# A new order of the groups of work on the five engines of a two-layer transformer kernel

## The diff under test

The five tables are replaced by others that hold the same groups. No instruction, size or buffer is changed; the rotation of the PSUM banks and the semaphore counts are worked out from the tables. `a:b:c` is group a with its indices: for xT the layer and the batch, for so the batch and the part.

```diff
--- before.py
+++ after.py
@@ -54,58 +54,58 @@
 
 
 PE_ORDER = table("""
-xT:0:0 pk:0 pq:0 xT:0:1 pk:1 pq:1 tok:0 kv:0:0 xT:0:2 kv:0:1 pk:2 pq:2 xT:0:3 pk:3 pq:3 kv:1:0 kv:1:1 S:0 S:1
-S:2 S:3 S:4 S:5 kv:2:0 S:6 S:7 mT:0 S:8 S:9 kv:2:1 S:10 T:0:0 S:11 T:0:1 T:1:0 T:1:1 S:12 mT:1 AV:0 T:2:0 T:2:1
-S:13 AV:1 S:14 T:3:0 T:3:1 hT:0 AV:2 S:15 T:4:0 S:16 AV:3 T:4:1 S:17 T:5:0 hT:1 T:5:1 T:6:0 S:18 S:19 mT:2 AV:4
-T:6:1 S:20 oT:0 T:7:0 S:21 wo0:0 T:7:1 AV:5 T:8:0 S:22 T:8:1 AV:6 T:9:0 hT:2 T:9:1 S:23 xT:1:0 AV:7 gate:0
-T:10:0 T:10:1 AV:8 T:11:0 hT:3 yk:0 mT:3 AV:9 tok:1 oT:1 lg:0 T:11:1 wo0:1 kv:3:0 hT:4 pte:0 T:12:0 AV:10 xT:1:1
-T:12:1 T:13:0 T:13:1 gate:1 AV:11 U:0 yk:1 hT:5 val:0 oT:2 lg:1 T:14:0 T:14:1 wo0:2 kv:3:1 pte:1 AV:12 U:1
-xT:1:2 val:1 xT:2:0 T:15:0 T:15:1 gate:2 q:0 yk:2 AV:13 sc:0 AV:14 hT:6 sc:1 AV:15 lg:2 hT:7 sc:2 oT:3 tp:0
-xT:2:1 sc:3 av1:0 wo0:3 q:1 tp:1 pte:2 sc:4 xT:1:3 U:2 gate:3 av1:1 tp:2 yk:3 val:2 tp:3 lg:3 sc:5 av1:2 av1:3
-tp:4 pte:3 wo1:0 U:3 sc:6 xT:2:2 sc:7 av1:4 val:3 q:2 tp:5 xT:3:0 sc:8 av1:5 tp:6 sc:9 r1:0 tp:7 sc:10 av1:6
-av1:7 xT:2:3 tp:8 q:3 tp:9 sc:11 sc:12 tp:10 wo1:1 sc:13 av1:8 av1:9 tp:11 sc:14 av1:10 av1:11 tp:12 sc:15 wo1:2
-tp:13 av1:12 xT:3:1 tp:14 r1:1 av1:13 xT:3:2 tp:15 av1:14 av1:15 r1:2 hid:0 wo1:3 hid:1 eo:0 eo:1 xT:3:3 hid:2
-r1:3 hid:3 eo:2 eo:3 hid:4 hid:5 eo:4 eo:5 hid:6 hid:7 eo:6 eo:7
+xT:0:0 pk:0 pq:0 xT:0:1 tok:0 pk:1 pq:1 kv:0:0 xT:0:2 kv:0:1 pk:2 pq:2 xT:0:3 pk:3 pq:3 kv:1:0 kv:1:1 S:0 S:1
+tok:1 S:2 S:3 S:4 S:5 kv:2:0 mT:0 S:6 S:7 S:8 kv:2:1 S:9 T:0:0 S:10 T:0:1 S:11 T:1:0 T:1:1 T:2:0 AV:0 T:2:1 S:12
+mT:1 S:13 S:14 AV:1 T:3:0 S:15 hT:0 S:16 T:3:1 AV:2 S:17 T:4:0 T:4:1 AV:3 T:5:0 S:18 S:19 mT:2 T:5:1 S:20 hT:1
+AV:4 oT:0 T:6:0 S:21 T:6:1 wo0:0 T:7:0 AV:5 S:22 T:7:1 T:8:0 AV:6 hT:2 T:8:1 T:9:0 S:23 xT:1:0 AV:7 gate:0 T:9:1
+T:10:0 T:10:1 AV:8 hT:3 yk:0 mT:3 T:11:0 AV:9 oT:1 T:11:1 lg:0 wo0:1 kv:3:0 hT:4 pte:0 T:12:0 T:12:1 AV:10
+xT:1:1 U:0 T:13:0 gate:1 AV:11 val:0 hT:5 yk:1 oT:2 T:13:1 T:14:0 lg:1 wo0:2 kv:3:1 T:14:1 AV:12 AV:13 pte:1
+xT:1:2 U:1 T:15:0 xT:2:0 val:1 gate:2 q:0 yk:2 T:15:1 sc:0 sc:1 lg:2 hT:6 AV:14 AV:15 sc:2 hT:7 tp:0 sc:3 xT:2:1
+pte:2 oT:3 q:1 wo0:3 av1:0 tp:1 U:2 sc:4 xT:1:3 av1:1 gate:3 val:2 tp:2 tp:3 yk:3 sc:5 av1:2 lg:3 sc:6 av1:3
+tp:4 wo1:0 pte:3 sc:7 U:3 xT:2:2 q:2 xT:3:0 val:3 tp:5 tp:6 sc:8 sc:9 tp:7 r1:0 av1:4 av1:5 sc:10 av1:6 av1:7
+tp:8 sc:11 xT:2:3 tp:9 q:3 wo1:1 tp:10 sc:12 sc:13 tp:11 av1:8 av1:9 sc:14 av1:10 av1:11 tp:12 sc:15 xT:3:1
+tp:13 wo1:2 hid:0 r1:1 av1:12 av1:13 xT:3:2 hid:1 tp:14 r1:2 tp:15 av1:14 av1:15 wo1:3 eo:0 eo:1 xT:3:3 hid:2
+r1:3 hid:3 eo:2 hid:4 eo:3 hid:5 eo:4 eo:5 hid:6 hid:7 eo:6 eo:7
 """)
 
 ACT_ORDER = table("""
-xTc:0:0 v0c:0 hi:0 xTc:0:1 hi:1 tokc:0 v0c:1 cst kvc:0:0 xTc:0:2 kvc:0:1 v0c:2 hi:2 xTc:0:3 hi:3 kvc:1:0 v0c:3
-kvc:1:1 kvc:2:0 MTc:0 kvc:2:1 e0:0:0 e0:0:1 e0:1:0 e0:1:1 MTc:1 e0:2:0 e0:2:1 ho:0 e0:3:0 e0:3:1 e0:4:0 ho:1
-e0:4:1 e0:5:0 e0:5:1 e0:6:0 MTc:2 e0:6:1 oTc:0 e0:7:0 e0:7:1 ho:2 e0:8:0 e0:8:1 e0:9:0 e0:9:1 xTc:1:0 ho:3
-e0:10:0 e0:10:1 e0:11:0 mkc:0 MTc:3 oTc:1 tokc:1 e0:11:1 ete:0 ho:4 kvc:3:0 e0:12:0 ptec:0 xTc:1:1 e0:12:1
-e0:13:0 ho:5 e0:13:1 mkc:1 exp0:0 oTc:2 ete:1 log0:0 e0:14:0 e0:14:1 ptec:1 kvc:3:1 xTc:1:2 exp0:1 xTc:2:0
-e0:15:0 e0:15:1 log0:1 qc:0 mkc:2 ho:6 e1:0 ho:7 e1:1 ete:2 oTc:3 pta:0 xTc:2:1 e1:2 e1:3 qc:1 ptec:2 pta:1
-xTc:1:3 e1:4 pta:2 mkc:3 exp0:2 ot:0 pta:3 ete:3 log0:2 ot:1 e1:5 ptec:3 pta:4 xTc:2:2 e1:6 e1:7 exp0:3 qc:2
-pta:5 xTc:3:0 log0:3 e1:8 pta:6 ot:2 pta:7 e1:9 xTc:2:3 e1:10 pta:8 qc:3 ot:3 pta:9 e1:11 e1:12 pta:10 ot:4
-pta:11 e1:13 ot:5 e1:14 pta:12 e1:15 pta:13 xTc:3:1 pta:14 ot:6 pta:15 xTc:3:2 ot:7 gelu:0 gelu:1 xTc:3:3 gelu:2
-gelu:3 gelu:4 gelu:5 gelu:6 gelu:7
+xTc:0:0 hi:0 v0c:0 xTc:0:1 hi:1 tokc:0 kvc:0:0 v0c:1 xTc:0:2 kvc:0:1 xTc:0:3 hi:2 v0c:2 hi:3 v0c:3 kvc:1:0 cst
+kvc:1:1 tokc:1 kvc:2:0 MTc:0 kvc:2:1 e0:0:0 e0:0:1 e0:1:0 e0:1:1 e0:2:0 e0:2:1 MTc:1 ho:0 e0:3:0 e0:3:1 e0:4:0
+e0:4:1 ho:1 e0:5:0 MTc:2 e0:5:1 oTc:0 e0:6:0 e0:6:1 e0:7:0 ho:2 e0:7:1 e0:8:0 e0:8:1 xTc:1:0 e0:9:0 ho:3 e0:9:1
+e0:10:0 e0:10:1 mkc:0 MTc:3 e0:11:0 oTc:1 e0:11:1 ete:0 ho:4 kvc:3:0 ptec:0 e0:12:0 xTc:1:1 e0:12:1 ho:5 e0:13:0
+exp0:0 mkc:1 oTc:2 e0:13:1 log0:0 ete:1 e0:14:0 kvc:3:1 e0:14:1 ho:6 ptec:1 xTc:1:2 xTc:2:0 e0:15:0 exp0:1 qc:0
+mkc:2 e0:15:1 log0:1 e1:0 e1:1 ho:7 ete:2 e1:2 pta:0 xTc:2:1 oTc:3 e1:3 ptec:2 qc:1 pta:1 xTc:1:3 e1:4 exp0:2
+pta:2 mkc:3 ot:0 log0:2 pta:3 e1:5 ete:3 ot:1 e1:6 pta:4 ptec:3 xTc:2:2 e1:7 qc:2 exp0:3 pta:5 xTc:3:0 pta:6
+log0:3 e1:8 pta:7 ot:2 e1:9 e1:10 pta:8 xTc:2:3 ot:3 e1:11 qc:3 pta:9 pta:10 e1:12 pta:11 ot:4 e1:13 e1:14 ot:5
+xTc:3:1 pta:12 pta:13 e1:15 gelu:0 xTc:3:2 ot:6 pta:14 pta:15 ot:7 gelu:1 xTc:3:3 gelu:2 gelu:3 gelu:4 gelu:5
+gelu:6 gelu:7
 """)
 
 DVE_ORDER = table("""
-st:0:0 ln:0:0 st:0:1 ln:0:1 st:0:2 st:0:3 sres:0 mid:0 lo:0 ln:0:2 sres:1 mid:1 lo:1 ln:0:3 sres:2 mid:2 lo:2
-sres:3 mid:3 lo:3 mx:0 mx:1 mx:2 mx:3 mx:4 mx:5 mparts:0 mx:6 mx:7 mx:8 mx:9 mx:10 mx:11 mparts:1 mx:12 mx:13
-mx:14 hn:0 mx:15 mx:16 mx:17 mparts:2 hn:1 mx:18 mx:19 mx:20 mx:21 awo0:0 mx:22 ln:1:0 hn:2 mx:23 gat:0 mparts:3
-hn:3 ym:0 smx:0 awo0:1 nrm:0 hn:4 ln:1:1 gat:1 um:0 hn:5 ym:1 smx:1 awo0:2 nrm:1 add0:0 ln:1:2 um:1 ln:2:0 gat:2
-add0:1 nm:0 hn:6 ym:2 nm:1 rc:0 smx:2 ln:2:1 hn:7 nm:2 nrm:2 rc:1 ptd:0 nm:3 rc:2 awo0:3 ln:1:3 rc:3 ptd:1 nm:4
-um:2 gat:3 rc:4 ptd:2 ym:3 ptd:3 smx:3 nm:5 nrm:3 add0:2 ptd:4 ln:2:2 awo1:0 nm:6 rc:5 um:3 nm:7 rc:6 rc:7
-ln:3:0 ptd:5 nm:8 add0:3 ptd:6 nm:9 rl:0 rc:8 ptd:7 ln:2:3 nm:10 rc:9 rc:10 ptd:8 ptd:9 nm:11 nm:12 rc:11 awo1:1
-nm:13 rc:12 ptd:10 ridx:0 ptd:11 ln:3:1 rwk:0 nm:14 rc:13 ptd:12 nm:15 rc:14 awo1:2 ptd:13 rc:15 ln:3:2 rl:1
-ptd:14 ptd:15 ridx:1 rl:2 awo1:3 base:0 rwk:1 ridx:2 ln:3:3 fin:0 fin:1 rl:3 base:1 ridx:3 fin:2 out:0 rwk:2
-fin:3 base:2 fin:4 rwk:3 fin:5 out:1 base:3 fin:6 out:2 fin:7 out:3
+st:0:0 st:0:1 ln:0:0 ln:0:1 st:0:2 sres:0 mid:0 lo:0 ln:0:2 sres:1 mid:1 st:0:3 lo:1 ln:0:3 sres:2 sres:3 mid:2
+mid:3 lo:2 lo:3 mx:0 mx:1 mx:2 mx:3 mx:4 mx:5 mparts:0 mx:6 mx:7 mx:8 mx:9 mx:10 mx:11 mparts:1 mx:12 mx:13
+mx:14 mx:15 mx:16 mx:17 hn:0 mparts:2 mx:18 mx:19 hn:1 mx:20 mx:21 awo0:0 mx:22 ln:1:0 hn:2 mx:23 gat:0 mparts:3
+hn:3 ym:0 smx:0 awo0:1 nrm:0 hn:4 ln:1:1 um:0 gat:1 hn:5 ym:1 smx:1 awo0:2 add0:0 nrm:1 ln:1:2 ln:2:0 um:1 gat:2
+ym:2 nm:0 nm:1 hn:6 smx:2 rc:0 add0:1 nm:2 hn:7 rc:1 ln:2:1 nrm:2 ptd:0 nm:3 rc:2 awo0:3 ptd:1 ln:1:3 rc:3 nm:4
+um:2 gat:3 ptd:2 ptd:3 rc:4 ym:3 nm:5 add0:2 smx:3 nm:6 ln:2:2 rc:5 nrm:3 ptd:4 awo1:0 nm:7 rc:6 um:3 ln:3:0
+rc:7 ptd:5 ptd:6 nm:8 add0:3 nm:9 rc:8 ptd:7 nm:10 rc:9 ln:2:3 rl:0 ptd:8 rc:10 nm:11 ridx:0 rc:11 ptd:9 ptd:10
+nm:12 awo1:1 nm:13 rc:12 ptd:11 nm:14 rc:13 ln:3:1 ptd:12 nm:15 ptd:13 rc:14 awo1:2 rl:1 ln:3:2 rwk:0 rc:15
+ridx:1 base:0 ptd:14 ptd:15 rl:2 ridx:2 awo1:3 rwk:1 fin:0 ln:3:3 fin:1 rl:3 rwk:2 ridx:3 out:0 base:1 base:2
+fin:2 fin:3 fin:4 out:1 rwk:3 fin:5 base:3 fin:6 out:2 fin:7 out:3
 """)
 
 POOL_ORDER = table("""
-vaset rstd:0:0 rstd:0:1 rstd:0:2 rstd:0:3 mask:0 mask:1 vecp mask:2 mask:3 bias:0:0 mask:4 mask:5 mask:6
-rstd:1:0 mask:7 bias:0:1 mask:8 mask:9 mask:10 mask:11 rstd:1:1 mask:12 bias:0:2 mask:13 pexp:0 ws:0 rstd:1:2
-rstd:2:0 pexp:1 bias:0:3 ws:1 mask:14 mask:15 rstd:2:1 norm:0 norm:1 rstd:1:3 norm:2 norm:3 norm:4 pexp:2
-bias:1:0 ws:2 bias:1:1 rstd:2:2 rstd:3:0 norm:5 norm:6 pexp:3 ws:3 norm:7 rstd:2:3 bias:1:2 norm:8 norm:9
-norm:10 r1b:0 norm:11 rstd:3:1 norm:12 r1c:0 bias:1:3 norm:13 norm:14 rstd:3:2 norm:15 r1b:1 r1b:2 r1c:1
-rstd:3:3 r1b:3 bias:2:0 bias:2:1 rstd:4:0 r1c:2 rstd:4:1 bias:2:2 bias:2:3 r1c:3 rstd:4:2 rstd:4:3
+vaset rstd:0:0 rstd:0:1 rstd:0:2 rstd:0:3 mask:0 vecp mask:1 bias:0:0 mask:2 mask:3 mask:4 mask:5 bias:0:1
+mask:6 rstd:1:0 mask:7 mask:8 mask:9 mask:10 bias:0:2 mask:11 rstd:1:1 mask:12 bias:0:3 pexp:0 ws:0 mask:13
+rstd:1:2 rstd:2:0 bias:1:0 pexp:1 mask:14 ws:1 mask:15 norm:0 rstd:2:1 bias:1:1 norm:1 norm:2 rstd:1:3 norm:3
+pexp:2 ws:2 norm:4 rstd:2:2 bias:1:2 norm:5 rstd:3:0 norm:6 norm:7 pexp:3 ws:3 rstd:2:3 norm:8 norm:9 r1b:0
+bias:2:0 norm:10 r1c:0 norm:11 rstd:3:1 norm:12 norm:13 bias:1:3 norm:14 rstd:3:2 r1b:1 norm:15 r1b:2 bias:2:1
+r1c:1 rstd:3:3 r1c:2 r1b:3 rstd:4:0 rstd:4:1 r1c:3 rstd:4:2 bias:2:2 bias:2:3 rstd:4:3
 """)
 
 SP_ORDER = table("""
-x:0 x:1 c:0 w0 x:2 c:1 w1:1 w1:2 c:2 so:0:0 so:0:1 so:0:2 so:1:0 so:1:1 so:1:2 si:0 so:2:0 so:2:1 so:2:2 si:1
-wo:0 one si:2 shift:0 so:3:0 so:3:1 vec so:3:2 wo:1 w1:0 shift:1 si:3 shift:2 shift:3 w12:0 w12:1 w12:2 w12:3
+x:0 x:1 w0 c:0 x:2 c:1 w1:1 w1:2 c:2 so:0:0 so:0:1 so:0:2 so:1:0 so:1:1 si:0 so:1:2 wo:0 so:2:0 vec si:1 so:2:1
+so:2:2 so:3:0 one so:3:1 so:3:2 shift:0 si:2 si:3 shift:1 shift:2 shift:3 w1:0 wo:1 w12:0 w12:1 w12:2 w12:3
 outd:0 outd:1 outd:2 outd:3
 """)
```

## What the kernel has to compute

```python
x = x + tanh(g_xattn[0]) * L0_xattn(layernorm(x), ctx, ctx, ...)   # 16 heads of 8, masked j < i
x = x + tanh(g_ffn[0])   * L0_ffn(layernorm(x), ...)               # 6 experts, top 1, rank 16, exp/log
x = x + tanh(g_xattn[1]) * L1_xattn(layernorm(x), ctx, ...)        # 8 heads of 64
x = x + tanh(g_ffn[1])   * L1_ffn(layernorm(x), ...)               # router on the mean, top 2 of 8 experts

# L0_xattn: softmax(where(keep, (q Wq)(k Wk)^T / sqrt(8), -inf)) (v Wv + b_v), then Wo + b_o
# L0_ffn:   gates from top 1 of x w_gate; tokens = A B; softmax(x tokens^T / sqrt(C)) val;
#           out = log(sum_e exp(delta) * gate)
# L1_ffn:   rw = softmax(mean(x) Wr + br); for the two best experts of the batch
#           gelu(x W1 + b1) W2 + b2, weighted; then layernorm with gamma and beta
```

## Baseline

| what | value |
|---|---|
| time, median of 3 runs | 204.18 us (203.66 to 204.18) |
| the profiled execution: its time, its span | 204.24 us, 202.2 us |
| TensorE matmuls busy | 181.8 us (90%) |
| VectorE busy | 142.5 us (70%) |
| ScalarE busy | 122.7 us (61%) |
| GpSimd busy | 105.4 us (52%) |
| granted TensorE clock | 1.0 of full speed |

### Profiler output for the unedited kernel

How to read it: one execution, slowest core, us unless ns; L and a number is a source line. 1 busy time by engine, 2 the same in 40 slices (tenths; PEclk the granted TensorE clock), 3 DMA queues, 4 the chain that set the end, 5 groups by cost and what they waited for, 6 DMA issues and landing times.

```text
span 202.2 us, 4352 instructions
## 1 busy us (share of the span) xinstructions
PE 181.8 (90%) x1516; PEld 128.4 (64%) x1516; DVE 142.5 (70%) x361; ACT 122.7 (61%) x313; POOL 105.4 (52%) x153
## 2 busy tenths in 40 slices
PE   0799789799999999999898999999999899999990
PEld 0588244254456857465675877667867679998980
DVE  1684499877996465678878585795798755857744
ACT  0665402777687795676795568788776737255250
POOL 7420000275457446594555938896695955095302
PEclk9999999999999999999999999999999999999999
DMA  5968994854000000000000000000006107347101
GB/s 97 342 188 228 284 206 104 243 132 63 8 5 0 3 3 0 0 3 0 3 0 3 0 3 0 0 3 0 0 2 181 58 3 233 110 130 200 60 26 52
DMA packets 14744, 15.04 MB, mean 74 GB/s; under 512 B 1695, under 2 KB 12164, under 8 KB 14724
## 3 DMA queue, kind: packets, MB, share of 16 engines
q1 hardware_dynamic: 13676, 14.28, 26.4%
q10 hardware_dynamic: 1048, 0.50, 1.1%
HBM read 10.98 MB, written 3.67 MB: 72 GB/s over the span
## 4 chain that ended last, share of the span: by engine, by line
PE 60%; DVE 19%; DMA 5%; ACT 4%; SPq 3%; POOL 3%; issue 3%; POOLq 0%; DVEq 0%; ACTq 0%
PE PS L1319 7%; PE PS L1329 7%; DVE MX L754 6%; PE PS L1135 6%; PE PS L1258 6%; PE PS L1287 5%; PE PS L1271 4%; DMA POOLED<-qk_scr 3%; ACT POOLED L650 3%; PE PS L1092 3%; PE PS L1299 3%; DVE XH L722 3%; DVE NM L857 2%; SPq L352 2%; DMA W<-in_w 2%
## 5 line engine op out<-in xcount | busy, mean ns | idle before, releaser
L458 POOL TENSOR_TENSOR POOLED<-POOLED,RC 128x512 f32<-128x512 f32 x32 | 32.8, 1047 | 13.9 <-DVE RC L866 13.9
L650 ACT ACTIVATE POOLED<-PS,NM 128x256 f32<-128x256 f32 x64 | 29.4, 480 | 7.0 <-DVE NM L857 5.1
L754 DVE TENSOR_REDUCE MX<-PS 128x4 f32<-128x1024 f32 (+1 forms) x24 | 28.5, 1221 | 6.8 <-PE PS L1097 6.6
L447 POOL TENSOR_SCALAR_AFFINE_SELECT PT<-PT 128x512 f32<-128x512 f32 x16 | 10.2, 638 | 41.0 <-ACT PT L570 41.0
L570 ACT ACTIVATE PT<-PS 128x768 f32<-128x768 f32 x32 | 24.8, 809 | 4.8 <-PE PS L1116 4.7
L857 DVE TENSOR_REDUCE NM<-PS 128x4 f32<-128x1024 f32 x16 | 19.4, 1218 | 3.5 <-PE PS L1258 3.2
L722 DVE TENSOR_SCALAR XH<-X,MV,RS 128x128 f32<-128x128 f32 x32 | 15.8, 536 | 4.8 <-POOL RS L416 4.8
L681 ACT ACTIVATE POOLED<-PS,BI 128x256 f32<-128x256 f32 x32 | 12.6, 475 | 10.7 <-PE PS L1319 8.7
L1258 PE MATMUL PS<-KT,VA 64*128 64x256 f32 x128 | 17.9, 400 | 0.1
L415 POOL TENSOR_SCALAR VE<-MV 128x2 f32<-128x2 f32 x20 | 5.3, 267 | 24.2 <-DVE MV L707 12.9
L1271 PE MATMUL PS<-CST,POOLED 128*128 128x128 f32 x128 | 17.1, 276 | 0.1
(11 more groups left out here) (146 smaller groups left out, 383.1 us busy)
## 6 DMA issues: line engine op xcount, KB each, us to landing
POOLED<-in_w SPq DMA_DIRECT2D x8, 512.0 KB, 4.0
POOLED<-qk_scr SPq DMA_DIRECT2D x8, 384.0 KB, 6.0
qk_scr<-POOLED SPq DMA_DIRECT2D x8, 192.0 KB, 2.4
qk_scr<-POOLED SPq DMA_DIRECT2D x8, 128.0 KB, 2.2
W<-in_w SPq DMA_DIRECT2D x3, 256.0 KB, 5.8
BI<-in_bias SPq DMA_DIRECT2D x8, 66.0 KB, 3.7
qk_scr<-POOLED SPq DMA_DIRECT2D x8, 64.0 KB, 2.6
out_x<-X SPq DMA_DIRECT2D x4, 128.0 KB, 1.8
```

The costliest lines, as they stand in the source:

```text
L458: g_.tensor_tensor(pr, pr, RC1[:, n % 2, 2 * h:2 * h + 2].unsqueeze(2).to_broadcast([P, 2, S]), ALU.mult).then_inc(s_p1p, 1)
L650: last = a.activation(PR[n % 3][:, h, it, :], pair("sc", n)[:, h * 512 + it * S:h * 512 + (it + 1) * S], ACT.Exp, bias=NM1[:, n % 2, 2 * h ...
L754: v.tensor_reduce(MX0[:, b, it, :, hw * k:hw * (k + 1)], pair("S", n).rearrange("p (r h j) -> p r h j", r=2, h=hw), AXX, ALU.max, negate=T ...
```

## A guess before measuring

TensorE was taken to bound the kernel over most of its length. Terms 1.5 + 0.4 + 0.5 + 0.2 = 2.6 us, taken as 2.0 us for losses: 204.2 - 2.0 = 202.2 us, range 199.9 to 204.6 us.

## On the chip

Faster: a run takes 0.97% less time than it did.

The new order takes 202.2 us (median of 16 runs, 201.69 to 203.92) where the kernel before took 204.27 us (median of 16 runs, 203.66 to 205.52). The ratio is 0.9903 with a 95% interval of 0.9883 to 0.9923: 2.0 us faster, as a sum what was forecast. The way there was another.

The account below looks back on a forecast made before the run.

Parts of the forecast that it names:

- The bound: Whole kernel: TensorE is busy 181.8 of 202.2 us, so only its idle time, or work moved into it, can pay.
- The early path: Loads to first scores: earlier split-table read ends TensorE's 1.2 us wait, VectorE's maxima start about 1.5 us sooner; 1.5 us.
- The load of W0: Start of the kernel: issued one slot, some 0.5 us, earlier; its landing releases the first projection.
- The group tok:1: On the path at 66.59 us for 0.39 us; moves into the slack of the early part; 0.4 us.
- The late part of the wait for the router: Late: hid:0 goes ahead of the second router product, where TensorE had waited 0.7 us for VectorE; 0.5 us.
- The middle: 80 to 100 us, with 2.0 us of idle TensorE: new order as likely to give as to take; counted 0.2 us.
- The early terms: The gains ahead of the steady part: 1.5 us from the early path and 0.4 us from moving tok:1.
- the flat 0.6 us taken off the sum for losses: Whole kernel: 2.6 us cut to 2.0 us, as paired buffers now come free in another order.
- the late term: The 0.5 us from putting hid:0 ahead of the second router product.
- The slower side: Late batch reads on SyncE, or hid:4 waiting for expert weights, stall TensorE 3 to 4 us: about 205.5 us; slower 0.13.

## Review

### Why the prediction was right in the sum and wrong in the path

The main cause of the measured outcome (202.2 us after 204.27, ratio 0.9903) is the new order behind the first gate product (gate:0, at 62.3 us). With the new order there alone, and the early part and SyncE's table as before, the kernel took 202.11 us, ratio 0.9892: the whole gain. The new early order on top of that brings it to 202.2 us, so it is worth nothing. Two things make up the gain, by the ends of TensorE's groups in the traces: about 1.1 us from fewer changes of matmul shape, almost all behind 108 us, and 0.9 us from the rest, mostly waits, between 62 and 108 us. That a change of shape costs time was measured by itself: 16 products over 64 rows, put between products over 128 rows, made the kernel 5.0 us slower than 16 products over 128 rows, 0.16 to 0.20 us for each change. The division into 1.1 and 0.9 us was read from the traces, and no run isolates it. Two runs warn against taking such prices for a time. With five pairs of av1 groups of the old order parted the kernel was 2.8 us slower where the prices gave 1.45, and with three groups moved beside their own kind it was 1.1 us slower where they gave 0.7 us faster. Moved groups open and close waits as well.

The bound. The prediction said that TensorE bounds the kernel and only its idle time, or work moved into it, can pay. The first half holds, the second is the step that failed in kind: the idle time of TensorE went from 20.4 to 20.6 us, and its busy time fell by 2.2 us at the same 1516 matmuls. About 1.4 us of that are changes of shape; the rest are short waits that the profile books as busy.

The early path, 1.5 us of the forecast. The issue of the read of the split tables did come 1.0 us earlier, but the read took 6.50 us instead of 6.06 and the first scores began 0.5 us earlier (23.06 us, 23.58 before), not 1.5. The load of W0, issued a slot earlier, gave nothing: the first projection began at 6.98 us, 6.92 before, because the chain then ran through the load of x and its norm, and the transpose ahead of the projection began at 6.43 us, 6.18 before. With that, TensorE was at work until 22.4 us in both, and the 1.2 us that it had waited for the read were the most that the read could give. Then the maxima's transpose, moved ahead of the next scores, stood 0.8 us for VectorE, and at the first gate product the new order was 0.1 us behind. This is the term that missed; what is left of it is zero. The new early order and SyncE's table alone, with the old order behind, do not measure it: that kernel took 205.73 us, because at the joint TensorE waited 1.1 us for a PSUM bank.

The group tok:1, 0.4 us. It moved into slack, at 24.3 us, as said, but the early part gave that back as well: no lead at the first gate product holds it, and with it in its old place, the early order of before ahead, the kernel took 202.11 us.

The late part of the wait for the router, 0.5 us. The wait of 0.7 us is gone, but TensorE now stands 0.5 us and 0.7 us ahead of the last av1 groups and the last wo1. The lead of the new order grew from 1.45 us at the 12th av1 group to 1.70 us at the end of the second eo group: 0.25 us, not 0.5. Another 0.2 us came in the last eo groups, which the prediction did not name.

The middle, 0.2 us. Between 80 and 100 us TensorE was busy for 17.96 us before and after, so the row that the term was sized by did not move. But between the first gate product and the 12th av1 group the new order gained 1.6 us (0.1 us behind at the one, 1.45 us ahead at the other): the term was 1.4 us too small.

The sum. The early terms (1.5 and 0.4 us) were 2.0 us too large, the middle was 1.4 us too small, and the flat 0.6 us taken off the sum for losses made up the difference; the late term, 0.25 us too large, met the 0.2 us of the last eo groups. That 202.2 us came out exactly is luck; the reasons given for it are not those of the gain.

The slower side. The later reads behind the first shift on SyncE did not hold TensorE up: no wait on such a read but the first is in the list. Nor did hid:4 wait for weights: it began right behind eo:2.

The Trainium skill, page "TensorEngine Tiling (Array Packing)", section "Key Properties", says that changing the tiling mode, not just the tile, drains TensorE. The traces agree: 0.63 instead of 0.43 us for a product, whichever way the change goes, and the weight load, which begins 0.21 us ahead of its product where shapes are equal, begins with it at a change.

### What to carry to other kernels

Where TensorE is busy nine tenths of the time, look at what it does while it counts as busy: measure the interval between the ends of equal groups by what stands before them, and a change between full, 64-row, 64-column and 32-column products shows as 0.1 to 0.2 us that no idle time of the matmuls tells of. The busy time of the weight loads does: it fell from 5.30 to 2.74 of 6 us where the shape changed at every product. Put equal shapes side by side only where another group covers the wait that this opens: three such moves alone saved 0.7 us of changes here and brought 1.6 us of waits. And take two traces' ends of the same group before believing in a gain on an early path; a lead of 0.5 us was gone ten microseconds later.

### What the runs showed of the hardware

- A change of matmul shape costs 0.16 to 0.20 us for float32 products of 256 columns, and the profile books it as busy. Between groups it reads 0.20 us (sc), 0.15 us (av1, tp), 0.14 us (AV) and 0.11 us (T, in bf16). One weight load of these groups takes 0.19, 0.14, 0.11 and 0.09 us.
- Where shapes are equal, a weight load of 0.19 us begins 0.21 us ahead of its product, under the product before it. At a change of shape the load and its product begin together (both at 185.30 us with the added 64-row products).
- In two of the traces the granted clock fell to half, the level of 1.2 instead of 2.4 GHz, for 3.4 us in the middle of the kernel: at 64.5 us in the run with the early order alone (0.53 over 64.4 to 68.0 us above), behind a gap of 1.1 us of TensorE, and at 39.7 us in the run with the av1 pairs parted, where the program still is that of before and TensorE was busy for 3.60 us between 35 and 40 us in both traces; the trace of before holds the full clock from there to the end of its span. It made TensorE 1.2 us later in the second, from the end of the first scores to that of the first gate product. So a single trace may carry such a microsecond, and the timed runs settle a difference of this size.
